# Normalised rows transposed by DMA from the fifth chunk on, a tile's queries ahead of keys and values

**Trace summary.** The page is one execution under the profiler, slowest core; times in us unless marked ns, Lnnn a source line. Parts: engine busy times, 40 slices in busy tenths (PEclk is TensorE's granted clock), DMA queues, the critical chain, the costliest instruction groups (busy, mean ns, idle before and its releaser), DMA issues.

```text
span 441.0 us, 11714 instructions; the slowest of 8 cores (428.5 to 441.0 us)
## 1 busy us (share of the span) xinstructions
PE 356.4 (81%) x3994; PEld 245.2 (56%) x3994; DVE 293.5 (67%) x521; ACT 205.4 (47%) x438; POOL 176.2 (40%) x128
## 2 busy tenths in 40 slices
PE   0555878899888888888987655999999975999993
PEld 0444666677666676677766544555555432555551
DVE  4325778888888789888898983344444431377676
ACT  1323777778877687777876554222222112100000
POOL 0005531544325433354433212056655311249664
PEclk9996999999999999999999985999999996999998
DMA  8970099495994958949798199348983999399984
GB/s 233 329 269 25 29 159 175 99 172 141 161 197 105 179 108 159 224 92 164 136 130 133 27 127 206 81 144 173 217 209 117 184 212 251 139 260 340 338 302 190
DMA packets 43721, 76.48 MB, mean 173 GB/s; under 512 B 19985, under 2 KB 20114, under 8 KB 43026
## 3 DMA queue, kind: packets, MB, share of 16 engines
q0 software_dynamic: 13152, 30.94, 39.2%
q1 hardware_dynamic: 27776, 36.22, 30.3%
q10 hardware_dynamic: 2738, 8.59, 5.7%
HBM read 71.80 MB, written 18.61 MB: 205 GB/s over the span
## 4 chain that ended last, share of the span: by engine, by line
PE 56%; DVE 13%; ACT 9%; issue 9%; DMA 8%; DVEq 2%; another core or an unknown queue 1%; POOL 0%; ACTq 0%; SPq 0%; POOLq 0%
PE psA L529 14%; PE psB L419 10%; ACT PP L944 8%; DVE nmx L642 6%; PE psP L450 6%; PE psA L554 5%; PE psA L433 4%; DMA QX<-xn_d,QX 4%; PE psB L554 3%; PE psP L554 3%; DMA g_d<-VO,QX 2%; PE psP L504 2%; DMA W<-x_halo 2%; PE psB L397 2%; PE psB L402 2%
## 5 line engine op out<-in xcount | busy, mean ns | idle before, releaser
L944 ACT ACTIVATE PP<-psA,nmx 128x288 bf16<-128x288 f32 x256 | 113.0, 502 | 47.0 <-DVE nmx L642 46.0
L642 DVE TENSOR_REDUCE nmx<-psA 128x2 f32<-128x576 f32 x128 | 94.7, 749 | 13.6 <-PE psA L438 11.7
L304 POOL TENSOR_SCALAR QX<-X,stats,rstd 128x1024 bf16<-128x1024 f32 x14 | 52.9, 3778 | 111.3 <-ACT rstd L921 111.3
L529 PE MATMUL psA<-W,QX 128*128 x368 | 84.7, 385 | 0.9 <-issue 0.9
L419 PE MATMUL psB<-QX,W 128*128 128x128 bf16 x1024 | 70.9, 225 | 11.7 <-ACT W L908 7.1
L419 PEld LDWEIGHTS psB<-QX,W 128*128 128x128 bf16 x1024 | 62.0, 101 | 12.8 <-issue 12.7
L954 ACT COPY PP<-psP 128x768 bf16<-128x768 bf16 x64 | 52.0, 813 | 21.6 <-PE psP L450 17.8
L433 PE MATMUL psA<-KV,QX 64*128 64x288 bf16 x256 | 38.3, 293 | 24.8 <-ACT PP L944 23.4
L529 PEld LDWEIGHTS psA<-W,QX 128*128 128x128 bf16 x368 | 35.7, 99 | 40.4 <-issue 3.2
L450 PE MATMUL psP<-c_bf,PP 128*128 128x128 bf16 x576 | 50.4, 226 | 4.1 <-ACT PP L944 4.1
L450 PEld LDWEIGHTS psP<-c_bf,PP 128*128 128x128 bf16 x576 | 33.8, 100 | 17.9 <-issue 5.1
(11 more groups left out here) (121 smaller groups left out, 509.7 us busy)
## 6 DMA issues: line engine op xcount, KB each, us to landing
W<-expert_t POOLq DMA_DIRECT2D x8, 2048.0 KB
W<-x_halo SPq DMA_DIRECT2D x20, 512.0 KB, 17.7
y<-W ACTq DMA_DIRECT2D x15, 512.0 KB, 9.0
X<-x_halo SPq DMA_DIRECT2D x14, 512.0 KB, 8.0
W<-wq SPq DMA_DIRECT2D x4, 1024.0 KB, 17.8
xn_d<-QX SPq DMA_DIRECT2D x16, 256.0 KB, 4.8
W<-g_d SPq DMA_DIRECT2D x16, 256.0 KB, 16.1
PP<-wo POOLq DMA_DIRECT2D x8, 256.0 KB
```

Source lines behind the costliest of these rows:

```text
L304: E.tensor_scalar(out=xnbf[ch % 2], in0=x_ch[ch], scalar1=stats2[:, (ch % 2) * 2:(ch % 2) * 2 + 1], scalar2=rstd[:, ch % 2:ch % 2 + 1], op ...
L529: ins = E.matmul(z[:, half * 512:half * 512 + 512], xT[c % 2][:, hb * 128:(hb + 1) * 128], w, start=(hb == 0), stop=(hb == HB - 1))
L642: E.reduce_max(nmx[:, (k % 4) * 2:(k % 4) * 2 + 2], psA[:, at:at + 1024].rearrange("p (a b) -> p a b", a=2)[:, :, 0:288], axis=AX, negate= ...
L944: ins = E.activation(out=P[w % 2][:, g * 1152 + i * 288:g * 1152 + (i + 1) * 288], in_=psA[:, at + g * 512:at + g * 512 + 288], func=AF.Ex ...
```

**Starting point.**

| | before |
|---|---|
| time, median of 3 runs | 445.3 us (444.7 to 445.69) |
| time of the profiled execution | 442.56 us |
| its span, slowest core (3) | 441.0 us |
| spans of the 8 cores | 428.5 to 441.0 us |
| TensorE, matmul, busy | 356.4 us (81%) |
| VectorE busy | 293.5 us (67%) |
| ScalarE busy | 205.4 us (47%) |
| GpSimd busy | 176.2 us (40%) |
| software DMA queue, share of 16 engines | 39.2% |
| hardware DMA queue of SyncE | 30.3% |

**Task.**

```python
xn = _layernorm(x, axis=-1)
q, k, v = xn @ Wq + bq, xn @ Wk + bk, xn @ Wv + bv
...
probs = softmax(einsum('bgrsd,bgswd->bgrsw', qg, k_win))       # row s sees rows s-128 .. s+127
s = einsum('bgrsw,bgswd->bgrsd', probs, v_win) @ Wo + bo
chosen = argmax(einsum('bsh,eh->bse', xn, gate_w))
g = silu(xn + expert_w[chosen] @ xn)
x = x + s * g
```

**Patch.** From chunk 4 on, `xnbf` goes to `xnT` by one DMA transpose on the SyncE queue, ahead of the chunk's store; chunks 0 to 3 are transposed as before. From tile 1 on the queries of tile T+1 move from steps 4 to 7 to steps 0 to 3, the keys and values of chunk T+3 from step 2 to step 5, with the matching outputs on VectorE and ScalarE. The routing's operations come two steps later, and the two products for the routing move to neighbouring places.

```diff
-        RANKS, TABLE = (26, 0), (28, 1)
+        RANKS, TABLE = (26, 1), (29, 0)
...
-            if s == 0 and 0 <= T + 3 < NCH:
+            if s == 0 and 0 <= T + 3 < 4:
                 piece["x", T + 3] = len(piece)
...
+        def transposed(ch):
+            return s_xtr[ch % 2], 16 * ((ch - 4) // 2 + 1)
...
+            def transpose_xn(ch):
+                E.wait_ge(s_xn, ch + 1)
+                E.wait_ge(s_q, 4 * (ch - 3) + 4)
+                E.dma_start_transpose(out=xnT[ch % 2].rearrange("p (c q) -> p c q", c=8),
+                                      in_=xnbf[ch % 2]).then_inc(s_xtr[ch % 2], 16)
...
             for T in range(-4, 17):
+                if 4 <= T + 4 < NCH:
+                    transpose_xn(T + 4)
                 if 1 <= T + 4 <= 16:
                     store_xn(T + 4)
...
             def ln_apply(ch):
                 E.wait_ge(s_rs, ch + 1)
-                E.wait_ge(s_tr, piece["x", ch - 2] + 1)
+                if ch - 2 < 4:
+                    E.wait_ge(s_tr, piece["x", ch - 2] + 1)
+                else:
+                    E.wait_ge(*transposed(ch - 2))
...
             def kv_proj(ch):
-                E.wait_ge(*copied(piece["x", ch]))
+                if ch < 4:
+                    E.wait_ge(*copied(piece["x", ch]))
+                else:
+                    E.wait_ge(*transposed(ch))
...
                 if ch >= 3:
-                    E.wait_ge(s_qt, 2 * (ch - 2))
+                    E.wait_ge(s_qt, 2 if ch == 3 else 2 * (ch - 1))
...
                 if r == 0:
-                    E.wait_ge(s_kev, t + 3 if t else 1)
+                    E.wait_ge(s_kev, (1, 4)[t] if t < 2 else t + 2)
+                    if t == 2:
+                        E.wait_ge(s_qt, 4)
...
-                if s == 0 and 0 <= T + 3 < NCH and T != 0:
+                if s == 0 and 0 <= T + 3 < 3:
                     ln_transposes(T + 3)
...
-                if s == 2 and 0 <= T + 3 < NCH:
+                if s == (2 if T < 1 else 5) and 0 <= T + 3 < NCH:
                     kv_proj(T + 3)
-                if s >= 4 and 0 <= T + 1 < NT and (T >= 0 or s < 6):
+                if T < 1 and s >= 4 and 0 <= T + 1 and (T >= 0 or s < 6):
                     q_proj(T + 1, s - 4)
+                if T >= 1 and s < 4 and T + 1 < NT:
+                    q_proj(T + 1, s)
...
-                if s == 0 and 1 <= T < NT:
+                if s == 0 and T == 1:
                     q_out(T, 1)
-                if s == 6 and 0 <= T + 1 < NT:
+                if s == (6 if T < 1 else 2) and 0 <= T + 1 < NT:
                     q_out(T + 1, 0)
+                if s == 4 and T >= 1 and T + 1 < NT:
+                    q_out(T + 1, 1)
...
-                if s == (T == 0) and 0 <= T + 3 < NCH:
+                if s == (T == 0) and 0 <= T + 3 < 4:
                     ln_out(T + 3)
...
-                if T == 13 and s == 5:
+                if T == 13 and s == 7:
                     route_choose()
...
-                if T == 15 and s == 3:
+                if T == 15 and s == 5:
                     route_rows()
...
-                if s == 3 and 0 <= T + 3 < NCH:
+                if s == (3 if T < 1 else 6) and 0 <= T + 3 < NCH:
                     kv_out(T + 3)
```

More of the change, by code:

```diff
@@ L164, in build_program @@
         s_xw = [sem("s_xw0"), sem("s_xw1")]
+        s_xtr = [sem("s_xtr0"), sem("s_xtr1")]
         s_kv = sem("s_kv")
@@ L855, in vector_program @@
                     ln_stats(T + 4)
-                if T == 13 and s == 5:
+                if T == 13 and s == 7:
                     route_choose()
-                if T == 13 and s == 6:
+                if T == 14 and s == 0:
                     route_choose_first()
-                if T == 13 and s == 7:
+                if T == 14 and s == 1:
                     route_choose_last()
-                if T == 14 and s == 1:
+                if T == 14 and s == 3:
                     route_chunks()
-                if T == 14 and s == 2:
+                if T == 14 and s == 4:
                     route_firsts()
-                if T == 14 and s == 4:
+                if T == 14 and s == 6:
                     route_ranks()
-                if T == 14 and s == 5:
+                if T == 14 and s == 7:
                     route_slots()
-                if T == 14 and s == 6:
+                if T == 15 and s == 0:
                     route_rows_hot(0)
-                if T == 14 and s == 7:
+                if T == 15 and s == 1:
                     route_rows_hot(1)
-                if T == 15 and s == 0:
+                if T == 15 and s == 2:
                     route_chunk_hot()
-                if T == 15 and s == 1:
+                if T == 15 and s == 3:
                     route_numbers()
-                if T == 15 and s == 2:
+                if T == 15 and s == 4:
                     route_experts()
-                if T == 15 and s == 3:
+                if T == 15 and s == 5:
                     route_rows()
```

**Forecast.** No single engine was taken to bound the tile: TensorE's order sets its second half, VectorE and ScalarE its first. 445.3 us less 5 gained plus 13 waiting gave about 453 us; predicted 452 us, 80% range 437 to 467.

**Effect.** Run time went up by 8.1%.

The changed kernel takes 481.68 us (median of 4 runs, 480.91 to 481.98), the kernel before 445.5 us beside it: a ratio of 1.0807, 95% interval 1.077 to 1.0843. It is slower, by 36 us.

What follows compares the result with a forecast made beforehand.

Steps and rivals of the forecast that it cites:

- The sum: Whole kernel: 445.3 us, less 5 us of freed work, plus 13 us of TensorE waiting, about 453 us.
- A transpose beside a load lands in 10 to 11 us: Tiles where a 2048 KB expert load starts: the chunk's DMA transpose, first in its queue, lands after about 10 to 11 us.
- TensorE needs it 8 to 9 us after the chunk is ready: Next tile, sixth of eight steps: TensorE reaches the chunk's keys and values about 8 to 9 us on.
- TensorE stands 2 us in each of seven tiles: Keys and values in tiles with an expert load: in-order TensorE waits some 2 us, about 13 us in all.
- The wait costs its own length: Unstated, at the keys and values: some 2 us of standing in seven tiles entered as about 13 us, nothing further added.
- Work taken from TensorE and VectorE gives 5 us: Query-tile loop: removing transposes and a copy per chunk gains 0.4 us a tile for 13 tiles, about 5 us.
- The routing, two steps later, has slack: Routing steps before the expert stage: coming two steps later, they have slack; no time was added for them.
- The way to the other side: Loop: transpose beats the load's first packets, lands within 8 us, nothing waits, 440 us; faster by over 0.2% had chance 0.36.

**Why the prediction was right in direction and wrong in size.**

The prediction was 452 us, 437 to 467, and slower with a chance of 0.58. It is 481.7 us.

The main cause is the one that it named, too small: the DMA transpose of a normalised chunk starts together with the load of an expert's 2048 KB, shares the DMA engines with it, and lands after TensorE needs it. While both had work, the engines moved one packet of under 512 B of the transpose for one of about 2 KB of the load (334 and 333 packets in 6 us), and the transpose has 1056. TensorE, whose program has the keys and values ahead of the next scores, then stands at the keys and values of every second tile: 26.2 us in seven waits on the slowest core, 23.6 to 34.6 us over the cores. With the loads cut to an eighth the transpose landed in 5.3 us in place of 10.9, no such wait was left in the loop, and the kernel took 442.6 us beside 443.2 us for the kernel before with the same cut. With the whole loads issued only after the transpose had landed it took 449.8 us, beside 443.6 us.

The sum forecast 8 us more, and 36 came. Of the 28 us between, roughly, the waits are 13 (26.2 in place of 13), the gain that didn't come is about 4, and the rest, some 11, is time lost beside the waits.

Step by step:

- *A transpose beside a load lands in 10 to 11 us, estimated between 6.3 us and 16.0 us for the transposes of heads.* Nearly right: it took 10.2 to 11.9 us in six of the seven tiles with a load on the slowest core. The seventh took 17.2 us and made the longest wait, 9.5 us. In one of the six, half of the transpose's packets (537 of 1056) were through before the load's first ones came; in the seventh none was, on any of the eight cores, and it took 16.1 to 18.2 us there. Why the load began earlier against it in that tile stays open. In the tiles in which no load starts the transpose took 7.6 to 11.8 us too, beside the rest of the load and the transposes of heads; in one of them TensorE came 13.7 us after the issue and waited for nothing. The Trainium skill, "DMA: Bandwidth & Descriptors", section "Queues, rings and completion order", says that a DMA engine takes turns between its queues packet by packet. The trace agrees: 745 packets of the load and 737 of the transpose went in the same 10 us.
- *TensorE needs it 8 to 9 us after the chunk is ready.* Right: 8.0 to 9.6 us in the seven tiles.
- *So TensorE stands 2 us in each of seven tiles, about 13 us.* Here the step failed. There were seven waits, but of 3.7 us in the mean (0.85 to 9.5 us), 26.2 us in all; the one of 9.5 us alone is more than half of the excess. A difference of two numbers as close as 8.3 and 11 carries the errors of both, and I took it as if it were known.
- *The wait costs its own length.* This stood unsaid in the sum and is wrong. After a wait of 4 us the granted clock was 0.50 for the next 3.3 us, and the first eight matmuls of the keys took 1.01 us where they take 0.61 in most tiles without a wait; VectorE and ScalarE had run dry. On core 6 the loop took 213.1 us after, and 176.0 us with small loads (core 1). Of these 37 us the waits in that stretch, six of the seven, are 22.5 us and the rest 14.6 us. By the starts of the normalisations, 5.7 us of the rest lies in the two tiles of the shortest wait, 0.85 us, where TensorE also stood 3.3 us on something the profile doesn't show and then ran at a granted clock of 0.50 for 5 us. Beside the other five waits the two tiles lost 1.4 to 2.5 us more. What part of that is the clock and what part the transfers of x and heads, which the added traffic slows too, was not separated.
- *Work taken from TensorE and VectorE gives 5 us.* Too much: with small loads the loop had 4.3 us less TensorE work and 5.3 us less VectorE work and was 1.4 us shorter, 0.1 us a tile. A likely reason, not tested: TensorE and VectorE now have their fuller half of the tile in common, 7.19 and 7.34 us in 8.25 us.
- *The routing, two steps later, has slack.* Partly: with small loads the stretch from the last normalisation to the first expert product is 0.7 us longer. In the changed kernel it is 8.2 us longer on core 6, with one wait of 3.66 us in it; the rest was not separated.
- *The way to the other side: the transpose gets ahead of the load, and only the gain of 5 us stays, 440 us.* This did not happen: only part of the transpose's packets got ahead. When the load was made to wait until the transpose had landed, TensorE's waits fell to 4.7 to 7.5 us, but some 6 us of loss remained and no gain came.

What the prediction left out is the transfers around it. When the new order had TensorE transposes and the DMA transposes ran beside it into a buffer that nobody reads, it took 467.6 us against 456.7 us without them; a load of x came late on most cores. And that order with all transposes on TensorE was itself slower than the kernel before, 456.7 against 446.6 us (ratio 1.007 to 1.0312), so queries first is no gain while TensorE transposes. With small loads the changed kernel, in the same order, was as fast as the kernel before.

**What to carry to other kernels.**

Before work moves from an engine to a DMA, ask what else starts on the DMA engines in that microsecond, and take the landing time from a stretch with that traffic, not from the mean. Count its packets as well as its bytes: beside a bulk load the two took turns packet for packet, and the second half of 1056 small ones took 10 us, in a transfer that can take 3 in all. If an engine waits for it before it goes on with its program, the slack is a difference of two uncertain times, and a wait can cost more than its length, here 1.4 to 2.5 us more in most tiles, as the engines behind ran dry and TensorE's granted clock fell to 0.50. Work taken from two engines that are nearly level need not shorten anything: 4.3 and 5.3 us less gave 1.4 us.

**What was not expected of the hardware.**

A DMA transpose of 128x1024 is not very slow by itself: 3.1 us at best, and 5.3 us in the median with small expert loads. But beside a whole load it is much slower than a store of the same 256 KB: a median of 10.9 us in the changed kernel, against 3.5 to 4.8 us for the stores of the kernel before beside the same loads. With small loads the stores of the kernel before took 2.4 us, 2.0 at best. (In the changed kernel the stores took 11.6 us, but there each is issued behind a transpose on the same queue.) The Trainium skill, "Advanced Engine Details and Errata", section "X-Bar Transpose (TRN2)", says that transposing DMAs are as fast as regular ones. The time to land of one tile doesn't bear this out here, 3.1 us at best against 2.0, and less so beside a load.

The point in time of a 2048 KB load was worth 30 us at the same bytes: 36 us above the kernel before with the load beside the transpose, 6 us above it with the load behind it.
